# Edge scores of the first stage on GpSimd and ScalarE instead of VectorE

**Trace summary.** The page is one execution under the profiler, slowest core; times in us unless marked ns, Lnnn a source line. Parts: engine busy times, 40 slices in busy tenths (PEclk is TensorE's granted clock), DMA queues, the critical chain, the costliest instruction groups (busy, mean ns, idle before and its releaser), DMA issues. The chain is left out here.

```text
span 1869.6 us, 29067 instructions
## 1 busy us (share of the span) xinstructions
PE 1513.0 (81%) x11057; PEld 808.4 (43%) x11057; DVE 1225.3 (66%) x2827; ACT 449.8 (24%) x768; POOL 1032.5 (55%) x1062
## 2 busy tenths in 40 slices
PE   4797999977638777777777787738999999999996
PEld 2353544543314444444444444403554455554554
DVE  3999999998746777777777777734444444444442
ACT  3232332333001212221222122122222222222222
POOL 1121212121277777777777765067777777777760
PEclk9898899989858889898988878968999999999998
DMA  7232332232199999999999999289999999999981
GB/s 245 78 95 71 95 100 77 81 118 76 55 400 399 399 404 387 401 408 391 403 405 396 404 396 352 104 319 408 408 403 398 397 404 403 400 398 408 406 351 58
DMA packets 170583, 556.15 MB, mean 297 GB/s; under 512 B 32161, under 2 KB 37144, under 8 KB 170080
## 3 DMA queue, kind: packets, MB, share of 16 engines
q0 software_dynamic: 128128, 418.07, 57.1%
q1 hardware_dynamic: 38708, 122.21, 18.0%
q10 hardware_dynamic: 3600, 13.93, 2.0%
HBM read 547.51 MB, written 54.98 MB: 322 GB/s over the span
## 5 line engine op out<-in xcount | busy, mean ns | idle before, releaser
L1119 POOL DMA_INDIRECT ring<-layer_rows,idx x360 | 388.8, 1080 | 147.9 <-issue 103.0
L1700 POOL DMA_INDIRECT ring<-layer_rows,idx x368 | 378.7, 1029 | 112.1 <-issue 110.0
L600 PE MATMUL mm<-w_sb,hT 128*128 128x512 f32 x800 | 361.7, 606 | 0.0
L1249 PE MATMUL acc<-ring,weight 128*32 128x256 f32 (+1 forms) x3600 | 300.1, 444 | 4.7 <-DVE weight L1391 4.7
L600 PEld LDWEIGHTS mm<-w_sb,hT 128*128 128x128 f32 x800 | 152.8, 196 | 174.3 <-issue 174.3
L1762 PE MATMUL acc<-ring,weight 128*32 128x512 f32 x1568 | 197.3, 610 | 32.8 <-ACT weight L1710 32.7
L1249 PEld LDWEIGHTS acc<-ring,weight 128*32 128x32 f32 (+1 forms) x3600 | 143.4, 129 | 113.3 <-issue 63.4
L477 POOL CAST row_l<-asd 128x4 bf16<-128x4 f32 x25 | 4.8, 191 | 336.3 <-DVE asd L689 336.3
L1356 DVE TENSOR_REDUCE highest<-wide 128x4 f32<-128x512 f32 x125 | 85.1, 681 | 148.7 <-PE wide L1203 147.9
L1844 DVE TENSOR_TENSOR weight<-neg_al,ring 128x128 f32<-128x128 f32 x100 | 29.1, 291 | 232.5 <-DMA ring<-layer_rows,idx 209.5
L1794 PE MATMUL mm_l<-w_high,hT_high 128*128 128x512 f32 x400 | 165.3, 413 | 1.8 <-DVE y L1876 1.8
(11 more groups left out here) (282 smaller groups left out, 2318.1 us busy)
## 6 DMA issues: line engine op xcount, KB each, us to landing
layer_rows<-row_l ACTq DMA_DIRECT2D x25, 544.0 KB
layer_rows<-row_l SPq DMA_DIRECT2D x25, 544.0 KB, 6.6
x<-xb SPq DMA_DIRECT2D x25, 512.0 KB
x1t<-x SPq DMA_DIRECT2D x25, 512.0 KB, 8.8
xt<-in_x_dram SPq DMA_DIRECT2D x24, 512.0 KB, 5.8
xb<-in_x_dram SPq DMA_DIRECT2D x24, 512.0 KB, 11.2
own<-layer_rows SPq DMA_DIRECT2D x24, 512.0 KB
out_dram<-y SPq DMA_DIRECT2D x24, 512.0 KB
```

The lines of the kernel that those rows point to most:

```text
L600: last = pe.matmul(mm[k][:, f * HALF:(f + 1) * HALF], hT[k][:, c, :], w_sb[:, c, f * HALF:(f + 1) * HALF], start=c == 0, stop=c == KC - 1)
L1119: pool.indirect_dma_start(out=ring[:, t % 2, blocks(c), :][:, q, :], out_offset=None, in_=lines_of(table0), in_offset=bass.IndirectOffsetO ...
L1249: last = pe.matmul(acc[t % 2][k * n:(k + 1) * n, h, :], by[:, k, h, :], ring[:, t % 2, blocks(c), h * C:(h + 1) * C][:, k, :], start=c == ...
L1700: pool.indirect_dma_start(out=fetched(t, c)[:, q, :], out_offset=None, in_=lines_of(table1), in_offset=bass.IndirectOffsetOnAxis(ap=idx, a ...
```

**Timings so far.**

| | before |
|---|---|
| time, median of 3 | 1870.69 us |
| profiled execution, its own time | 1870.98 us |
| its span | 1869.6 us |
| TensorE busy | 1513.0 us (81%) |
| VectorE busy | 1225.3 us (66%) |
| ScalarE busy | 449.8 us (24%) |
| GpSimd busy | 1032.5 us (55%) |
| first stage, matmuls of the projection | to about 498 us |

**Reference program.**

```python
N, E, H, C, D_IN = 3125, 50000, 4, 256, 1024
h = jnp.maximum(_layernorm(x, axis=-1), 0.0)
xp = (h @ W).reshape(N, H, C)
a_src = jnp.einsum('nhc,hc->nh', xp, att_src)
a_dst = jnp.einsum('nhc,hc->nh', xp, att_dst)
e = jax.nn.leaky_relu(a_src[src] + a_dst[dst], 0.2)
# then: softmax of e over the edges of each dst, the weighted sum of xp[src],
# bias, relu, added to x; then the second layer in the same manner
```

**Modification.** GpSimd multiplies a tile's `xp` by the attention vectors, in four instructions of 512 columns (two heads each) into two product buffers; ScalarE sums each head's 256 products with the accumulator of an activation (a copy in place), eight for each tile, of tile i-1 within its step i. The three small copies of the scores move to GpSimd. GpSimd's scatters of a step now stand behind that step's splitting of scores and its list of chunks is shifted by one, which keeps the order of scatters and splits; the products stand ahead of both. ScalarE copies `xp` out before it stores the row of the tile before, not after. VectorE's wait for the weights ahead of the loop is gone with its scores.

```diff
--- before.py
+++ after.py
@@ -188,6 +188,8 @@
     VA_STEP = 17
     STEP = RUN // PULL
     ROOT = float(D) ** 0.5
+    HEADS = H // 2
+    GROUPS = 2 * H // HEADS
     with ExitStack() as ctx:
         ctx.enter_context(nc.cleanup_on_exit())
 
@@ -210,7 +212,7 @@
         std = [sb(f"std_l0_{k}", [P, 1]) for k in range(2)]
         rstd = [sb(f"rstd_l0_{k}", [P, 1]) for k in range(2)]
         nbias = [sb(f"nbias_l0_{k}", [P, 1]) for k in range(2)]
-        prod = sb("prod", [P, C])
+        products = [sb(f"products{k}", [P, HEADS, C]) for k in range(2)]
         asd = [sb(f"asd{k}", [P, 2, H]) for k in range(2)]
         eps = sb("eps", [P, 1])
 
@@ -298,6 +300,7 @@
         hT_done = sem("hT_done")
         mm_done = sem("mm_done")
         xp_copied = sem("xp_copied")
+        multiplied = sem("multiplied")
         scored = sem("scored")
         scores_kept = sem("scores_kept")
         score_split = sem("score_split")
@@ -479,6 +482,20 @@
                 then(pool.tensor_copy(parts16[:, :, 1], rest[:, 0, :]), score_split)
                 then(pool.tensor_tensor(rest[:, 1, :], rest[:, 0, :], parts16[:, :, 1], ALU.subtract), rest_done)
                 then(pool.tensor_copy(parts16[:, :, 2], rest[:, 1, :]), score_split)
+                then(pool.tensor_copy(row[k][:, D:D + H], asd[k][:, 0, :]), scores_kept)
+                then(pool.tensor_copy(a_src[:, i, :], asd[k][:, 0, :]), scores_kept)
+                then(pool.tensor_copy(a_dst[:, i, :], asd[k][:, 1, :]), scores_kept)
+
+            def multiply_scores(i):
+
+                pool.wait_ge(xp_copied, i + 1)
+                for n in range(GROUPS):
+                    j, first = n // (H // HEADS), n % (H // HEADS) * HEADS * C
+                    if GROUPS * i + n >= 2:
+                        pool.wait_ge(scored, HEADS * (GROUPS * i + n - 1))
+                    pool.tensor_tensor(products[n % 2][:, :, :].rearrange("p h c -> p (h c)"),
+                                       row[i % 2][:, first:first + HEADS * C],
+                                       att_bc[:, j, first:first + HEADS * C], ALU.mult).then_inc(multiplied, 1)
 
             pool.wait_ge(empty_out, 32)
             pool.wait_ge(pull_ready, 1)
@@ -489,11 +506,13 @@
                     out=pulled[:, cols], out_offset=None, in_=pack_d,
                     in_offset=bass.IndirectOffsetOnAxis(ap=pull_idx[:, j:j + 1], axis=0),
                     bounds_check=last_pull, oob_is_err=False).then_inc(pulled_in, 16)
+            pool.wait_ge(weights_in, 16 * (KC + 2))
             for i in range(TILES):
-                for c in chunks_of(i - 3):
+                multiply_scores(i)
+                split_scores(i)
+                for c in chunks_of(i - 2):
                     scatter(c)
-                split_scores(i)
-            for c in chunks_of(TILES - 3) + chunks_of(TILES - 2) + chunks_of(TILES - 1):
+            for c in chunks_of(TILES - 2) + chunks_of(TILES - 1):
                 scatter(c)
             pool.wait_ge(scattered, 16 * CHUNKS)
 
@@ -536,6 +555,14 @@
                 if i >= 2:
                     act.wait_ge(row_out[k], 16 * (i // 2))
                 act.activation(row[k][:, 0:D], mm[k][:, :], ACT.Copy).then_inc(xp_copied, 1)
+
+            def add_up(i, groups):
+                for n in groups:
+                    j, first = n // (H // HEADS), n % (H // HEADS) * HEADS
+                    act.wait_ge(multiplied, GROUPS * i + n + 1)
+                    for h in range(HEADS):
+                        act.activation(products[n % 2][:, h, :], products[n % 2][:, h, :], ACT.Copy,
+                                       accum_out=asd[i % 2][:, j, first + h:first + h + 1]).then_inc(scored, 1)
 
             def store_row(i):
                 if i == 0:
@@ -561,19 +588,24 @@
                     keep_transposed(i + 1, 0)
                 if i + 2 < TILES:
                     statistics(i + 2)
+                if i >= 1:
+                    add_up(i - 1, range(0, GROUPS // 2))
                 if i + 1 < TILES:
                     keep_transposed(i + 1, 1)
                 if i + 2 < TILES:
                     normalise(i + 2)
                 if i >= 1:
+                    add_up(i - 1, range(GROUPS // 2, GROUPS))
+                keep_xp(i)
+                if i >= 1:
                     store_row(i - 1)
-                keep_xp(i)
                 if i == LIST_STEP + 1:
                     act.wait_ge(list_turned, 2)
                     act.activation(idx0[:, :, :].rearrange("p c w -> p (c w)"), aux[0][:, 0:RC * NWP], ACT.Copy)\
                         .then_inc(list_kept, 1)
                     act.activation(loc0[:, :, :].rearrange("p c w -> p (c w)"), aux[1][:, 0:RC * NWP], ACT.Copy)\
                         .then_inc(list_kept, 1)
+            add_up(TILES - 1, range(GROUPS))
             act.wait_ge(va_turned, 1)
             act.activation(va_rows[:, :], aux[0][0:2 * KC, 0:P], ACT.Copy).then_inc(va_kept, 1)
             store_row(TILES - 1)
@@ -678,24 +710,6 @@
                 dve.wait_ge(rstd_done, i + 1)
                 dve.scalar_tensor_tensor(out=nbias[k][:, :], in0=shift_m[k][:, :], scalar=ROOT, in1=rstd[k][:, :],
                                          op0=ALU.mult, op1=ALU.mult).then_inc(norm_done, 1)
-
-            def score(i):
-                k = i % 2
-                dve.wait_ge(xp_copied, i + 1)
-                if i >= 2:
-                    dve.wait_ge(score_split, PARTS * (i - 1))
-                for h in range(H):
-                    for j in range(2):
-                        dve.tensor_tensor_reduce(out=prod[:, :], in0=row[k][:, h * C:(h + 1) * C],
-                                                 in1=att_bc[:, j, h * C:(h + 1) * C], scale=1.0, scalar=0.0,
-                                                 op0=ALU.mult, op1=ALU.add, accum_out=asd[k][:, j, h:h + 1])\
-                            .then_inc(scored, 1)
-                        dve.wait_ge(scored, i * (2 * H) + 2 * h + j + 1)
-                dve.tensor_copy(a_src[:, i, :], asd[k][:, 0, :]).then_inc(scores_kept, 1)
-                dve.tensor_copy(a_dst[:, i, :], asd[k][:, 1, :]).then_inc(scores_kept, 1)
-                if i >= 2:
-                    dve.wait_ge(row_out[k], 16 * (i // 2))
-                dve.tensor_copy(row[k][:, D:D + H], asd[k][:, 0, :]).then_inc(scores_kept, 1)
 
             def split_edges():
                 dve.wait_ge(edges_in, 160)
@@ -870,7 +884,6 @@
             fields()
             for c in chunks_of(-1):
                 rank_chunk(c)
-            dve.wait_ge(weights_in, 16 * (KC + 2))
             for i in range(TILES):
                 for c in chunks_of(i - 3):
                     keep_run(c)
@@ -884,7 +897,6 @@
                     list_by_dst()
                 if VA_STEP <= i and i - VA_STEP < KC:
                     score_w1(i - VA_STEP)
-                score(i)
             for c in chunks_of(TILES - 3):
                 keep_run(c)
             merge_shared()
```

**Outcome.** Change in run time: +0.9%.

The changed kernel takes 1886.6 us (median of 4 runs, 1885.63 to 1888.9), against 1869.97 us for the kernel before in the same series (median of 4, 1868.53 to 1871.72). The ratio is 1.009, 95% interval 1.0077 to 1.0104. The profiled execution took 1885.63 us, its span is 1884.2 us.

A forecast was written before the change was run, and what follows sets the result against it. The prediction took TensorE's own work to bound the first stage: of its 40.6 us idling 28 to 34 us go, 3 us come back at the end, net about 27 us, giving 1844 us, 1834 to 1866 in 8 of 10.

The forecast's parts named there:

- VectorE and TensorE are both nearly full, and VectorE's lateness causes TensorE's idle time: First stage: VectorE busy 376.9, TensorE 362.4 of 403 us; of TensorE's 40.6 us idling, mostly for VectorE, 28 to 34 go.
- VectorE sheds over 110 us and falls to about 70% busy: First stage: 200 multiply-and-sum instructions (84.8 us), accumulator reads and three copies per tile leave VectorE, taking it from 94% to 70%.
- GpSimd loses time beside VectorE: First stage, line 479: a 4-column GpSimd cast that should take 0.2 us averages 1.32 us beside VectorE.
- A product costs 1 to 2 us: First stage: four 512-column GpSimd products per tile, 1 to 2 us each; up to about 2.5 us would fit.
- ScalarE has room for the sums: First stage: 200 ScalarE activations of 256 columns, 0.55 us each, 4.4 us per tile; ScalarE is busy 122.6 of 403 us.
- The last tile costs 3 us: End of the first stage: only the last tile's scores lie bare, adding about 3 us.
- The rival: First stage: GpSimd's products near 3 us overfill a tile period of about 17.5 us, ScalarE stalls, 1890 us; slower 0.09.

The follow-up runs named there:

- iotas: The changed kernel with each GpSimd product replaced by two 512-column GpSimd writes into the same buffer that read nothing in SBUF: 1847.44 us, ratio 0.9881.
- short products: The changed kernel with each GpSimd product cut from 512 to 4 columns, ScalarE's sums, all waits and orders kept: 1842.82 us, ratio 0.9869.

**Why the prediction was wrong.**

The forecast was 27 us faster (1844 us, 1834 to 1866); the kernel became 16.6 us slower.

The main cause: GpSimd's products and VectorE's instructions with two inputs in SBUF don't run at the same time. A product can keep VectorE standing for its 1.23 us, four in a row for 4.9 us. VectorE's four spreading instructions, which build the operands that TensorE needs to pack the edges, got 62.3 us longer in total with unchanged work. The number that shows it: with the products replaced by GpSimd writes that last as long and read nothing (GpSimd busy for 207.2 instead of 209.8 of 403 us), everything else as in the changed kernel, it took 1847.4 us instead of 1886.6. So taking the scores off VectorE was worth 21.8 us (from 1869.2 us), and the hold cost 39.2 us, more than that. And the four products alone, added to the old kernel with their results unused, made that kernel 56.2 us slower, from 1869.2 to 1925.4 us.

The Trainium skill, SBUF — State Buffer, "Who interferes with whom", states this rule: a VectorE instruction with two SBUF inputs contends with a GpSimd instruction that reads SBUF, not with one that only writes it. The traces agree: the 14-column instruction `place` took 1269 ns on average in the kernel with products and 174 ns in the one with iotas. The scan, one of whose inputs is in PSUM, has a mean of 3887 ns both before and after the change.

Step by step:

- **VectorE and TensorE are both nearly full, and VectorE's lateness causes TensorE's idle time: right.** With the products out of its way the stage gave back 24.6 us by the last tile with products of 4 columns (498.22 to 473.61), a little under the 28 to 34 us that were forecast. TensorE's wait for the spread parts, 22.6 us before, fell to 3.2 us in that kernel.
- **VectorE sheds over 110 us and falls to about 70% busy: this is the step that failed.** Between 95 and 498 us it fell from 94% to 88%, and over the whole kernel by 17.7 us. A part of the 110 us was mis-sized: the forecast added 84.8 us of sums and 16.3 us of accumulator reads, but the reads overlap the sums, which start every 0.47 us. With short products VectorE's busy time fell by 90.5 us (1225.3 to 1134.8), with iotas by 86.2 us, and it was at 74 to 75% of the stretch. The rest, 68.5 us between the kernel with iotas and the changed one (1139.1 and 1207.6 us), is time held by the products; the forecast had put that at nothing.
- **GpSimd loses time beside VectorE: right, but half of what happens.** The forecast had read it from the cast at line 479 of the old kernel, 1.32 us instead of 0.2, and priced it as GpSimd's loss alone. The hold works the other way as well: VectorE stands beside GpSimd's longer instructions. These two lines of the old kernel's timeline show the half that was read: the small cast stands for as long as VectorE's two-input instruction, and ends with it.

```profile
489.60 1.67 POOL L479 CAST row_l<-rest 128x4 bf16<-128x4 f32 x1
489.61 1.60 DVE L810 TENSOR_TENSOR of_window<-win_T,windows 128x1400 f16<-128x1400 f16 x1
```

- **A product costs 1 to 2 us: right.** Four undisturbed ones took 4.91 us, 1.23 each; with GpSimd's own waits the mean is 1.49. By the Trainium skill, GPSIMD Engine Reference, "Elementwise — side-by-side cycle accounting", a two-input GpSimd instruction needs about 2.6 cycles per element; at its 1.2 GHz that would be an estimate of 1.1 us for 512, a little below the trace.
- **ScalarE has room for the sums: right, and they were cheaper than estimated.** They start every 0.40 us in an undisturbed row, not 0.55, since the accumulator read overlaps. With all 200 of them in place the kernel with short products took 1842.8 us. Moving ScalarE's store of the row to a later place, which took away 42.7 us of its waits for GpSimd, changed nothing (1885.3 us).
- **The last tile costs 3 us: 5.0 us,** from the last copy of `xp` to GpSimd's first instruction of the next stage (18.60 us instead of 13.60). The four products take 4.92 us there and start 2.4 us late, behind GpSimd's work for the tile before; before, VectorE's sums came at once. With short products that stretch was 14.05 us.
- **The rival came near in time (1890 us) for another reason.** It had GpSimd's products stretch to 3 us until GpSimd was full. GpSimd was busy for 52% of the stretch and its products took 1.49 us; VectorE was the one that stood.

Why the balance is 16.6 us slower, when VectorE's busy time still fell by 17.7 us, was read from the traces and not tried by itself. Before, VectorE's work came in an order that fitted TensorE's needs, with the scores at its end. Now holds of up to 5.6 us fall on the spreading, which TensorE waits for: tile 21 alone (counted from 0) took 27.06 us instead of 18.03. Not all of that is the products' doing: it took 21.31 us with short products, and in both VectorE waits there for a scatter's transfer to free its run buffer (8.49 us with short products, 8.87 us in the changed kernel), a wait that the kernel before does not have and that the forecast did not name. Add the 5.0 us at the end. How much products placed elsewhere in a tile would save wasn't run, nor what the old order of the scatters would.

**What to carry to other kernels.**

Elementwise work with SBUF inputs moved from VectorE to GpSimd may still be paid for by VectorE, as here, if VectorE runs two-input instructions from SBUF meanwhile: count each GpSimd instruction's length as time that VectorE may lose too, and look whether those that would meet stand on the path. A tiny instruction with an outlandish mean in the trace of before (1.32 us for four columns) was the sign of it here; read such a sign in both directions. To price such a move ahead, add the unread operation to the old kernel, and if it slows it, the move starts with that debt.

**What the runs showed of the hardware.**

- The hold can last over a queue of GpSimd instructions, not only over the one under way: a 0.17 us instruction of VectorE waited through four products in a row (5.60 us, with the 0.6 us of a scatter's end before them). It doesn't always do so: at 165 us of the changed kernel an instruction of VectorE was done 2.86 us after four products had begun, 2.6 us before they ended.
- For the spreading instructions, with two inputs in SBUF, it goes by what GpSimd reads, not by its load: beside GpSimd writes of the same length and number their means were 174 and 858 ns, as without them.
- Two inputs are not the only case. This one and the two behind it have one input tensor of 640 columns each; they took 3349, 1448 and 1441 ns beside the products, 553, 494 and 493 ns in the kernel before, and 773, 774 and 776 ns beside the iotas. They ran once each, so they weigh 4.7 us in the changed kernel.
- A held instruction counts as busy in the page. VectorE's busy share stayed at 88% with about a fifth less work; it shows when a mean length is compared with its twin in the other trace.
- GpSimd's indirect DMA issues to the source lists grew as well, from 1037 to 1581 ns in the changed kernel and to 1334 and 1341 ns in the kernels with short products and with iotas; neither cause nor cost was looked for.
